# Five expert tiles from a first table while the last batch is sent, routing by pairs of tiles, later constants

## The diff under test

Batches 0 and 1 are routed whole as before; batches 2 and 3 are routed as pairs of tiles, six routings in all, each with its statistics, logits, choice and places. The last two stand in the tail. After the last tile's residual, `early_table` counts the full tiles of 128 rows that each expert has from batches 0 to 2 and lists the first five; the sync engine loads them when batches 0 to 2 have landed. `rest_table`, on VectorE after the third expert tile's rows, lists the other 34. ScalarE's four pad writes follow its first four gelus, and tiles 5 to 7 are loaded when pads and all sends have landed. The matmuls that kept TensorE busy behind the sends are gone. On VectorE the router's constants and the fourth batch's layernorm statistics move from before the first tile into batch 0.

```diff
+    NE = -(-((B - 1) * S - E * (P - 1)) // P)          # 5
+        ROUTED = [range(TT * b, TT * b + TT) for b in range(B - 2)]
+        ROUTED += [range(2 * h, 2 * h + 2) for h in range((B - 2) * TT // 2, NT // 2)]
+        NR = len(ROUTED)
+        TAIL = NR - 2
+        def routing(i, later):
+            return [r for r in range(TAIL) if ROUTED[r][-1] + 2 + later == i]
...
 # sync engine
-            sp.wait_ge(tab_ready, 1)
-            for e in range(E // 2):
-                write_pad(sp, e)
-            sp.wait_ge(tab_ready, 2)
-            sp.wait_ge(pads_done, 16 * E)
-            sp.wait_ge(pre_done, 16 * (NTOK * TOPK // 1024 + 1))
-            for t in range(TT):
-                sp.wait_ge(sent[t], 32 * B)
-            for u in range(R):
+            sp.wait_ge(pre_done, 16 * (NTOK * TOPK // 1024 + 1))
+            sp.wait_ge(tab_ready, 1)
+            for t in range(TT):
+                sp.wait_ge(sent[t], 32 * (B - 1))
+            for u in range(NE):
+                load(u, u, True)
+            sp.wait_ge(tab_ready, 2)
+            for e in range(E // 2):
+                write_pad(sp, e)
+            sp.wait_ge(tab_ready, 3)
+            sp.wait_ge(pads_done, 16 * E)
+            for t in range(TT):
+                sp.wait_ge(sent_last[t], 32)
+            for u in range(NE, R):
                 load(u, u, True)
...
 # GpSimd
-            prepare(B - 2)
-            send(B - 2)
-            send(B - 1)
-            send(B)
+            for r in range(B - 2, NR):
+                if r < TAIL:
+                    prepare(r)
+                send(r)
+                if r == B - 2:
+                    identity(B - 3)
             identity(B - 2)
             identity(B - 1)
...
 # ScalarE
-            act.wait_ge(tab_ready, 1)
-            for e in range(E // 2, E):
-                write_pad(act, e)
             for u in range(R):
                 gelu(u, u)
+                if u == 0:
+                    act.wait_ge(tab_ready, 2)
+                if u < E // 2:
+                    write_pad(act, E // 2 + u)
...
 # TensorE
-            for k in range(6):
-                pe.wait_ge(pace, k + 1)
-                keep_warm(ps_s[:, 3, :], 3)
-            keep_warm(ps_s[:, 3, :], 6)
-            for t in range(TT):
-                pe.wait_ge(sent[t], 32 * B)
-            keep_warm(ps_s[:, 3, :], 6)
-            pe.wait_ge(tab_ready, 2)
+            ranks(TAIL)
+            fill_x2n(NR - 1)
+            logits(NR - 1)
+            ranks(NR - 1)
+            pe.wait_ge(t_used, fill("rk", NR - 1)[0] + 1)
+            pe.wait_ge(tab_ready, 1)
             pe.wait_ge(ld_ffn, 32)
...
                     up(j - 1, (j - 1) % 2)
+                if j - 2 == NE:
+                    pe.wait_ge(tab_ready, 3)
                 if 0 <= j - 2 < NJ:
                     down(j - 2, j % 2, expert_of(j - 2))
...
 # VectorE
-            for b in range(1, B):
+            for b in range(1, B - 1):
                 stats1(b)
-            dve.wait_ge(consts, 14)
-            ...
+            def router_constants():
+                ...
...
             def step(kind, n, t):
                 less_max(kind, n, t)
+                if t == 2 and kind == "first":
+                    stats1(B - 1)
...
+                for r in routing(i, 0):
+                    refine2(r)
+                if t == 3 and kind == "first":
+                    router_constants()
+                    refine1(slice(NT - TT, NT), 3)
+                for r in routing(i, 2):
+                    place(r)
...
+            def early_table():
+                count_tiles(True)
+                dve.tensor_scalar(gap[:, :], ntile[:, :], -float(P), float(REGION), ALU.mult, ALU.add)
+                link(dve.tensor_tensor_scan(ntsum[:, :], ntile[:, :], zero8[:, :], 0.0, ALU.add, ALU.add))
+                dve.memset(early[:, E:E + 1], 0.0)
+                link(dve.tensor_scalar(earlier[:, 1:E + 1], ntsum[:, :], float(NE), None, ALU.min))
+                link(dve.tensor_tensor(early[:, 0:E], earlier[:, 1:E + 1], earlier[:, 0:E], ALU.subtract))
+                link(dve.tensor_tensor(full[:, :], early[:, 1:E + 1], early[:, 0:E], ALU.subtract))
+                link(dve.tensor_scalar(full[:, :], full[:, :], float(P), float(REGION), ALU.mult, ALU.add))
+                dve.tensor_scalar(ahead[:, :], early[:, 0:1], float(P), None, ALU.mult)
+                tile_table(slice(0, NE), 0, gap[:, :], None)      # seven instructions
+            def rest_table():
+                count_tiles(False)                                # three instructions
+                link(dve.tensor_tensor(ntile[:, :], ntile[:, :], early[:, 0:E], ALU.subtract))
+                link(dve.scalar_tensor_tensor(gap[:, :], ntile[:, :], -float(P), full[:, :], ALU.mult, ALU.add))
+                link(dve.tensor_tensor_scan(ntsum[:, :], ntile[:, :], zero8[:, :], 0.0, ALU.add, ALU.add))
+                tile_table(slice(NE, NJ), 0, gap[:, :], ahead[:, 0:1])
...
             batches(dve, step)
-            residual(NT - 2, 2).then_inc(stats_ready, 1)
-            refine2(B - 1)
+            refine2(TAIL)
+            residual(NT - 2, 2)
             weigh(NT - 1, 1)
             residual(NT - 1, 3).then_inc(stats_ready, 1)
-            choose(B - 1)
-            refine2(B)
-            place(B - 1)
-            choose(B)
-            place(B)
+            early_table()
+            choose(TAIL)
+            refine2(NR - 1)
+            place(TAIL)
+            choose(NR - 1)
+            place(NR - 1)
...
                     take_w1(j, j % 2)
                     take_rows(j, j % 2)
+                if j == 2:
+                    rest_table()
+                    dve.wait_ge(tab_ready, 3)
```

More of the change, by code:

```diff
@@ L159, in build @@
         zero8 = sb("zero8", [P, E])
+        early, earlier = sb("early", [P, E + 1]), sb("earlier", [P, E + 1])
+        full, ahead = sb("full", [P, E]), sb("ahead", [P, 1])
         jot_i, jot = sb("jot_i", [P, NJ], I32), sb("jot", [P, NJ])
@@ L218, in build @@
         sent = [sem(f"sent{t}") for t in range(TT)]
+        sent_last = [sem(f"sent_last{t}") for t in range(TT)]
         tab_ready, lg_c, zeroed = sem("tab_ready"), sem("lg_c"), sem("zeroed")
@@ L235, in build @@
         block = es.enter_context(nc.Block())
[L239 to L246, removed]
@@ L247, in build @@
-        PRE_XN, PRE_Q, PRE_V = B, B + 1, B + 2
[L248 to L260, removed]
@@ L264, in part @@
[L264 to L283, removed]
@@ L285, in router_fill, with batch_of, part @@
-        def router_fill(r, what):
-            return fill(stage(r), r + 1, FILLS[what + "'" if r == B else what])
+        ROUTED = [range(TT * b, TT * b + TT) for b in range(B - 2)]
[4 more added lines that the diff above has]
+            return [r for r in range(TAIL) if ROUTED[r][-1] + 2 + later == i]
+        def batch_of(r):
+            return ROUTED[r][0] // TT
+        def part(r):
+            return range(ROUTED[r][0] % TT, ROUTED[r][-1] % TT + 1)
@@ new lines, in x2n_fills, with add_fills, add_x2n @@
+        def x2n_fills(r):
+            tiles = list(part(r))
+            return [(h, tiles[2 * h:2 * h + 2]) for h in range(-(-len(tiles) // 2))]
+        PRE_XN, PRE_Q, PRE_V = B, B + 1, B + 2
+        FILLS = {}
+        def add_fills(*names):
+            for name in names:
+                FILLS[name] = B + 3 + len(FILLS)
+        def add_x2n(r):
+            add_fills(*[("x2n", r, h) for h, _ in x2n_fills(r)])
+        for i in range(NT):
+            n, t = divmod(i, TT)
+            add_fills(*[("lg", r) for r in routing(i, 2)])
+            if i >= 1:
+                add_fills(*[("T", i - 1, p) for p in range(len(PIECES))])
+            if t == 3 and n < B - 1:
+                add_fills(("q", n + 1))
+            add_fills(*[("rk", r) for r in routing(i, 2)])
+            if t == 1 and n < B - 1:
+                add_fills(("xn", n + 1))
+            for r in routing(i, 1):
+                add_x2n(r)
@@ L289, in slots_of, with fill @@
+        add_fills(*[("T", NT - 1, p) for p in range(len(PIECES))])
+        for r in range(TAIL, NR):
+            add_x2n(r)
+            add_fills(("lg", r), ("rk", r))
+        def fill(*name):
+            return FILLS[name], FILLS[name] % 2
         def slots_of(r):
-            _, tiles = part(r)
-            return slice(tiles[0], tiles[-1] + 1), TT if r == B else 0
+            tiles = part(r)
+            return slice(tiles[0], tiles[-1] + 1), (TT + 1) * (r % 2)
         def stand_alone(eng):
@@ L456, in destinations, with prepare @@
                     pool.tensor_copy(rows[:, :, D + 1:D + 2].bitcast(I32), to[:, :, c:c + 1]).then_inc(dest_ready, 1)
[L458 to L461 removed]
+            def prepare(r):
+                b, ts = batch_of(r), slots_of(r)[0]
+                pool.wait_ge(row_ready, r + 1)
+                pool.tensor_copy(rows2[b][:, ts, 0:D], rows1[b][:, ts, 0:D]).then_inc(rowb_ready, 1)
             def send(r):
[L465 to L467 removed]
```

(194 more changed lines are left out.)

85 lines of the change are left out of this document (39 added, 46 removed).

## The computation

```python
x = x + xattn(layernorm(x), ctx, ctx, mask, Wq, bq, Wk, bk, Wv, bv, Wo, bo)   # H = 16, DH = 8
def ffn(x):                                    # called with layernorm(x)
    logits = x @ router_w + router_b           # (4, 512, 9)
    probs = softmax(logits)
    top_v, top_i = top_k(probs, 2)
    gates = sum(one_hot(top_i, 9) * top_v[..., None], axis=-2)
    h = gelu(einsum('btd,edf->ebtf', x, w1))   # 8 experts, F = 512
    y = einsum('ebtf,efd->ebtd', h, w2)
    return einsum('bte,ebtd->btd', gates[..., :8], y) + gates[..., 8:] * x
x = x + ffn(layernorm(x))
```

## The kernel as it stood

| quantity | value |
|---|---|
| median of 3 runs (lowest, highest) | 236.57 us (234.52, 237.36) |
| the profiled execution: time, span in the trace | 236.83 us, 235.1 us |
| mean granted TensorE clock | 0.912 of full speed |
| busy share of the span: TensorE, VectorE, ScalarE, GpSimd | 84%, 65%, 43%, 43% |
| stages in the trace: attention; routing tail; expert tiles; final sums | to about 118 us; 118 to 142; 142 to 220; from 220 |
| first scores (PE, L779) end at; one table on VectorE runs from, to | 15.06 us; 128.96, 132.71 us |
| chain that ended last: `up` of three successive expert tiles starts at | 146.96, 148.86, 150.75 us |
| granted clock 13-24, 24-47, 47-118, 118-142, 142-150, 150-220 us | 0.96, 0.79, 1.00, 0.73, 0.74, 1.00 |

### Profiler output for the unedited kernel

The page is one execution under the profiler, slowest core; times in us unless marked ns, Lnnn a source line. Parts: engine busy times, 40 slices in busy tenths (PEclk is TensorE's granted clock), DMA queues, the critical chain, the costliest instruction groups (busy, mean ns, idle before and its releaser), DMA issues.

```text
span 235.1 us, 5330 instructions
## 1 busy us (share of the span) xinstructions
PE 197.0 (84%) x1515; PEld 166.0 (71%) x1518; DVE 151.9 (65%) x496; ACT 101.0 (43%) x209; POOL 101.4 (43%) x147
## 2 busy tenths in 40 slices
PE   7894799999998999999744939999999999999200
PEld 2452488878876887778732319999999999999200
DVE  3699949798889788998856603545555455554135
ACT  2511456677866786578563102333333333333000
POOL 8269101000207840782177782454545444444400
PEclk9999569999999999999985785999999999999855
DMA  3607995000001100110011412122222222220088
GB/s 102 179 0 316 285 336 149 1 3 0 3 1 41 42 0 3 38 39 3 1 53 44 141 42 54 52 72 67 64 66 62 68 62 68 57 58 5 3 273 263
DMA packets 20133, 18.31 MB, mean 78 GB/s; under 512 B 3207, under 2 KB 16576, under 8 KB 20111
## 3 DMA queue, kind: packets, MB, share of 16 engines
q1 hardware_dynamic: 16687, 13.91, 20.3%
q0 software_dynamic: 2272, 3.75, 5.0%
q10 hardware_dynamic: 1152, 0.37, 0.6%
HBM read 10.54 MB, written 8.43 MB: 81 GB/s over the span
## 4 chain that ended last, share of the span: by engine, by line
PE 58%; DVE 21%; ACT 7%; DMA 5%; issue 4%; POOL 2%; SPq 1%; POOLq 0%; DVEq 0%; ACTq 0%
PE ps_s L938 15%; PE ps_av L812 11%; PE ps_av L947 8%; PE ps_o L947 7%; PE ps_t L803 5%; DVE sc L1075 4%; DVE mx L1071 4%; DMA pair_sb<-pairs 3%; ACT ex L658 3%; PE ps_s L779 2%; PE ps_s L715 2%; PE ps_t L929 2%; ACT xn_sb L564 2%; POOL slots L473 2%; PE ps_o L791 1%
## 5 line engine op out<-in xcount | busy, mean ns | idle before, releaser
L520 POOL DMA_INDIRECT pairs<-yg,xg x39 | 38.2, 980 | 40.6 <-DVE yg L1219 39.5
L694 ACT ACTIVATE hT<-ps_s 128x512 f32<-128x512 f32 x39 | 23.3, 597 | 58.7 <-PE ps_s L938 58.7
L473 POOL DMA_INDIRECT slots<-rows,slot x32 | 31.6, 987 | 32.8 <-DVE slot L1137 24.6
L938 PE MATMUL ps_s<-xgT,w_now 128*128 128x128 f32 x312 | 43.2, 283 | 0.0
L812 PE MATMUL ps_av<-vbd,exT 128*128 128x99 f32 x320 | 40.3, 280 | 0.0
L812 PEld LDWEIGHTS ps_av<-vbd,exT 128*128 128x128 f32 x320 | 39.2, 199 | 1.4 <-issue 1.4
L938 PEld LDWEIGHTS ps_s<-xgT,w_now 128*128 128x128 f32 x312 | 39.6, 199 | 0.1
L1212 DVE COPY w_now<-w_sb 128x512 f32 x39 | 17.4, 447 | 19.5 <-issue 15.8
L1071 DVE TENSOR_REDUCE mx<-ps_s 128x8 f32<-128x616 f32 x32 | 25.4, 793 | 2.9 <-PE ps_s L779 2.5
L1075 DVE TENSOR_TENSOR sc<-ps_s,mx 128x616 f32<-128x616 f32 x32 | 25.6, 800 | 1.1
L658 ACT ACTIVATE ex<-sc 128x1232 f32<-128x1232 f32 x16 | 19.7, 1229 | 14.4 <-DVE sc L1075 14.2
(11 more groups left out here) (162 smaller groups left out, 242.5 us busy)
## 6 DMA issues: line engine op xcount, KB each, us to landing
xg<-slots SPq DMA_DIRECT2D x39, 65.0 KB, 1.8
pairs<-zeros SPq DMA_DIRECT2D x4, 512.0 KB, 4.4
w_sb<-in_L_ffn_w SPq DMA_DIRECT2D x1, 2048.0 KB, 11.2
pair_sb<-pairs SPq DMA_DIRECT2D x3, 512.0 KB, 5.0
x_sb<-in_x SPq DMA_DIRECT2D x4, 256.0 KB, 6.3
out<-out_sb SPq DMA_DIRECT2D x3, 256.0 KB, 3.0
pairs<-yg,xg POOLq DMA_INDIRECT x39, 2.2
slots<-rows,slot POOLq DMA_INDIRECT x32, 2.3
```

What stands on the lines that cost most here:

```text
L473: pool.indirect_dma_start(slots, bass.IndirectOffsetOnAxis(ap=slot[k][:, t, c:c + 1], axis=0), rows[:, t, :], None, bounds_check=ROWS - 1, ...
L520: pool.indirect_dma_start(pairs, bass.IndirectOffsetOnAxis(ap=xg[:, u, D + 1:D + 2].bitcast(U32), axis=0), yg[:, u % 4, :], None, bounds_c ...
L694: act.activation(hT[:, u % 2, :], ps_h[u % 2], ACT.Gelu).then_inc(h_used, 1)
L938: m = pe.matmul(ps_h[par][:, P * c:P * (c + 1)], w1_now[:, par, P * c:P * (c + 1)], xgT[:, par, :], start=True, stop=True)
```

## On the chip

The kernel now needs 2.0% more time.

The changed kernel takes 242.11 us (median of 4 runs, 239.15 to 243.99) against 236.97 us of the kernel before beside it; the ratio is 1.0201 (95% interval 1.015 to 1.0251). It is slower, by 1.5 to 2.5%, where 229 us were forecast. The profiled execution took 242.62 us, its span is 240.8 us, 5.7 us longer than before.

What follows compares the result with a forecast made beforehand. Three stretches were taken as bound separately: the start by VectorE alone, batch 3 by a busy VectorE, the tail by GpSimd's sends and what follows them. Sum: 236.57 - 5 + 2 - 4.5 = about 229 us, range 223.5 to 233.5 us.

Steps and rivals of the forecast that it cites:

- I count 1 us back, so minus 5 us: Start: first maximum about 6.2 us earlier, 1 us of the moved VectorE work returning in batch 0; net minus 5 us.
- I count plus 2 us: Batch 3: pair routing runs choose, place and refine once more on VectorE, some fifteen short instructions; plus 2 us.
- The first products should start some 7 us earlier: Tail: with half of batch 2 sent earlier, the first expert products, before at 141.88 us, start some 7 us earlier.
- The stage from tile 5 on only about 4.5 us earlier: Tail: later last send, pad writes between gelus and few early tiles limit the gain from tile 5 on to 4.5 us.
- TensorE standing still before tile 5, perhaps at half clock.: Tail: TensorE asks for tile 5 before finishing tiles 3 and 4, so it idles, perhaps at half clock; no separate size.
- The strongest other side: Tail and batch 3: pad writes and second table hold tile 5, batch 3 grows 6 us; about 238 us, no separate chance.

## Looking back

### Why the prediction was wrong

The change made the kernel 5.1 us slower (242.11 against 236.97 us), where 229 us were forecast. The main cause: the routing of batch 2 by pairs of tiles, together with the new place that GpSimd's identity part has between its sends, lengthens attention by 4.5 us (77.14 instead of 72.62 us from batch 1's first softmax maximum to the weighing of the last tile), and neither of the two gains that were to outweigh it arrives. Against the forecast the tail is off most, by 6.1 us, then the start by 5.0 and attention by 2.5. The early tiles' gain is given back to a wait of the load of tile 5 for pad writes that are issued behind gelus, and the start's gain to a collision of VectorE with GpSimd. With these three obstacles taken away the same early tiles, late constants and pair routing of batch 3 run in 227.34 us.

- **"I count 1 us back, so minus 5 us" (the start).** Failed: batch 1 began at 45.55 us, 45.57 before. (In two more executions with this start it began at 43.68 and 45.07, so 0 to 1.9 us were won against the one profiled execution of the kernel before.) The first maximum did start 6.3 us earlier (16.89 instead of 23.20), but so did the refining of the layernorm, which now fell beside GpSimd's four additions. Three tiny VectorE instructions took 3.1 us instead of 0.5; ScalarE and TensorE waited, and TensorE's granted clock was 0.62 from 24 to 30 us, so that twenty products took 4.43 us. With the additions held back until the refining was done, batch 1 began at 40.47 us, and at 39.64 in the kernel with all three obstacles removed: the 5 us that were forecast, give or take the spread. The kernel before had shown the sign: the conversion of 9 numbers took 1.22 us beside the same additions, and 0.17 us in the changed kernel, where it runs alone at 43.76 us. The forecast took it for the cost of the work. It was a wait, which stays where the additions are and meets whatever work is moved there.

- **"I count plus 2 us" (routing by pairs).** Right in direction, mis-sized: 4.5 us. Of it 1.5 fall into batch 2, whose last step now holds the first pair's refining (batch 3's first maximum at 94.32 instead of 92.78 us), and 1.3 into the first steps of batch 3, where the forecast had put its 2. The last 1.6 us were not in the forecast at all: in the last tile TensorE, which had waited longer, runs at a clock of about 0.76 instead of 1.00. A copy held up by GpSimd's identity part, whose place the change moved, adds 0.6 us to that wait. With batch 2 routed whole again and the identity part back in its place, the stretch is 72.60 us, the old length, and the kernel takes 238.99 us; which of the two brings the last 1.6 us back stays open.

- **"The first products should start some 7 us earlier" (the tail).** Right: 16.2 us after the last weighing instead of 23.7. The early table took 3.4 us (3.7 were estimated).

- **"The stage from tile 5 on only about 4.5 us earlier" (the tail).** Failed: tile 5's products come 35.9 us after the last weighing, 1.6 us later than before (34.3). The mechanism was named, the pad writes between the gelus, but its length was not counted: the fourth pad write needs the fourth gelu, that needs the fourth `up`, and that needs the second table on VectorE, which ended at 147.04 us; so it was issued at 150.52 us and the load went out at 153.01. With six of the eight pad writes on the sync engine this distance is 31.5 us (31.75 in the kernel with all three obstacles removed) and the kernel takes 235.86 us, level with the kernel before. This gain of 2.8 us on the kernel before is still less than the forecast 4.5. In that trace the fourth `up` waits more than 3 us behind the second table, and its eight products take 1.87 us, at the full clock 1.06; no run moves the second table, so what it costs is read from the trace and not tested.

- **"TensorE standing still before tile 5, perhaps at half clock."** Right: it stood 4.10 us before tile 5's transpose, and from 154 to 159 us its granted clock was 0.66.

- **The strongest other side, about 238 us** (tile 5 held to where it was, 6 us lost in batch 3, only the start gained), named the two losses that came, 1.6 and 4.5 us. But it too held the start's gain to be safe, and a time over 2% slower was given a chance of only 0.06.

### What to carry to other kernels

A duration in a trace is a cost only if it stays when its neighbours move: a tiny instruction that takes seven times its length elsewhere is a wait, and whatever is moved into the same stretch inherits it. A write that someone waits for belongs on a queue with nothing before it: behind a compute instruction it inherits that instruction's whole chain. And work that is split in two to start earlier pays its fixed instructions twice on the engine that sets the pace; here 2.9 to 4.5 us of attention for sends that were worth 0.8 us of the tail.

### What the runs showed of the hardware

GpSimd's elementwise additions held up small VectorE instructions whose inputs lie in SBUF until the running addition was over: 1.19 us beside an addition of 1.27 us, 0.17 us without it. In a chain in which each needs the one before, the next one then met the next addition. VectorE's big maximum and subtraction, which read the scores from PSUM, kept 0.79 and 0.80 us beside the same additions. The Trainium skill, page "SBUF — State Buffer", section "Who interferes with whom", says that a VectorE instruction with two SBUF inputs contends with a GpSimd instruction that reads SBUF, and section "SBUF: two separate sides" that whichever starts first has the shared ports for the whole instruction while the other fully blocks; the trace agrees, with the 1.19 us above. The same shows in the second table of the changed kernel: of two tensor-by-tensor instructions of equal shape (128x272) the one that began during GpSimd's multiplication took 0.81 us, the one that began ahead of it 0.44.

A wait of some 3 us was paid twice on TensorE. After 3.31 us of standing its granted clock was 0.62 from 24 to 30 us, a mix of its two levels, 2.4 and 1.2 GHz, and the same twenty products took 4.43 us instead of 2.37. How much is paid differs from execution to execution: in two others with the same start, after 3.29 and 3.31 us of standing, they took 3.74 and 4.36 us. With 2.3 us of VectorE's waiting taken away (refining ends at 21.33 instead of 23.62 us) TensorE stood 0.92 us there, its clock stayed at 1.00, and the next batch began 5.1 us earlier (3.2 at the least, against the best of the other executions).
